# Experts phase: the router's products moved inside the first base product, one adapter copy moved ahead of chunk weights, and the down adapters' splits held until the routing weights exist

### Which function is being tuned?

```python
# B, L, D = 2 sequences per core, 112 tokens, 512; E, TOP_K, RANK, DFF = 8, 2, 8, 1376
logits = x @ W_router
scores = jax.nn.sigmoid(logits)
biased = scores + expert_bias
_, topk_idx = jax.lax.top_k(biased, TOP_K)
topk_scores = jnp.take_along_axis(scores, topk_idx, axis=-1)
topk_w = topk_scores / (topk_scores.sum(-1, keepdims=True) + 1e-08)
one_hot = jax.nn.one_hot(topk_idx, E, dtype=x.dtype)
expert_weights = (one_hot * topk_w[..., None]).sum(axis=2)
w = expert_weights[..., None]
gate = x @ W_gate + _lora(x, sA_gate, sB_gate, scale) + _expert_lora(x, A_gate, B_gate, w, scale)
up = x @ W_up + _lora(x, sA_up, sB_up, scale) + _expert_lora(x, A_up, B_up, w, scale)
hidden = jax.nn.silu(gate) * up
out = hidden @ W_down + _lora(hidden, sA_down, sB_down, scale) + _expert_lora(hidden, A_down, B_down, w, scale)
```

### What was edited?

Three moves, with no operation added or removed. TensorE runs the router's products after the gate half of `base(0)` instead of after both halves. ScalarE copies the high part of `b_up` ahead of `weights_hi(1)`, and `weights_hi(2)` comes behind the two sigmoids; on VectorE `weights_lo(2)` comes behind the router. GpSimd starts the down adapters' splits only when `w_at` is there.

```diff
@@ gpsimd
                 pool.wait_ge(b_hi, n + 1)
                 pool.tensor_tensor(lo[:, :].bitcast(FP32R), rows[:, :], hi[:, :], ALU.subtract).then_inc(adapters_split, 1)
+            pool.wait_ge(w_at, 1)
             for n, (rows, chunks) in enumerate(((P, slice(0, FC - 1)), (FR, slice(FC - 1, FC)))):
@@ scalar
                 act.activation(xs[:, :, b * S:(b + 1) * S], tokens_T(b), ACT.Copy).then_inc(xs_out, 1)
+            act.activation(b_up[0][:, :].bitcast(FP32R), pre.b_up[0][:, :], ACT.Copy).then_inc(b_hi, 1)
             weights_hi(1)
-            weights_hi(2)
             for b in range(B):
                 act.wait_ge(logits, b + 1)
                 act.wait_ge(logits_out, b + 1)
                 act.activation(score[:, b, :], tb[b][0:S, 0:E], ACT.Sigmoid).then_inc(logits_out, 1)
-            act.activation(b_up[0][:, :].bitcast(FP32R), pre.b_up[0][:, :], ACT.Copy).then_inc(b_hi, 1)
+            weights_hi(2)
             act.wait_ge(wT_done, B)
@@ tensor (base_half(c, i) is the body of base's old loop for half i; base(c) runs both)
-            base(0)
+            base_half(0, 0)
             for b in range(B):
                 pe.wait_ge(xs_out, b + 1)
                 for t in range(DT):
                     ins = pe.matmul(tb[b][0:S, 0:E], xs[:, t, b * S:(b + 1) * S], pre.w_router[:, t, :], start=t == 0, stop=t == DT - 1)
                 ins.then_inc(logits, 1)
+            base_half(0, 1)
             base(1)
@@ vector
             weights_lo(1)
-            weights_lo(2)
 
             dve.wait_ge(logits_out, B + 1)
             ...
                             hot[:, :, :].unsqueeze(3).broadcast_to([S, B, E, R])).then_inc(w_at, 1)
 
+            weights_lo(2)
             dve.wait_ge(wT_out, 1)
```

More of the change, by code:

```diff
@@ L1621, in product, with base_half @@
                 return ins
-            def base(c):
[L1625 to L1630, removed]
+            def base_half(c, i):
+                rows = rows_of(c)
+                dst, hi, lo, taken = ((gb, gate_hi, gate_lo, gs_done), (ub, up_hi, up_lo, h_done))[i]
+                if c >= BANKS:
+                    pe.wait_ge(taken, c - BANKS + 1)
+                pe.wait_ge(gu_split, 2 * c + i + 1)
+                product(dst[c % BANKS][0:rows, 0:T], [((hi_of(hi, c)[:, t, :], lo[:, t, cols_of(c)]), [x[:, t, :] for x in xnT]) for t in range(DT)], more=True)
+            def base(c):
+                for i in range(2):
+                    base_half(c, i)
             def adapters(c):
```

### Where does the old version spend its time?

How to read it: one execution, slowest core, us unless ns; L and a number is a source line. 1 busy time by engine, 2 the same in 40 slices (tenths; PEclk the granted TensorE clock), 3 DMA queues, 4 the chain that set the end, 5 groups by cost and what they waited for, 6 DMA issues and landing times. The chain is left out here.

```text
span 394.1 us, 6170 instructions; the slowest of 8 cores (390.2 to 394.1 us)
## 1 busy us (share of the span) xinstructions
PE 349.6 (89%) x2095; PEld 271.0 (69%) x2095; DVE 265.1 (67%) x634; ACT 201.4 (51%) x695; POOL 120.4 (31%) x149
## 2 busy tenths in 40 slices
PE   6698989899879998899999999998888685899996
PEld 6234444555557767687888778887777585899974
DVE  0677978788757867758675976667445279698610
ACT  1035644867636848657555956565341271485300
POOL 1035195288035534322141323212021077000000
PEclk9699999999899999999999999999999999699999
DMA  4992893000000009202510121003197070000001
GB/s 123 280 266 58 283 220 67 0 2 1 2 1 2 0 5 226 91 2 81 188 53 2 19 90 53 2 0 107 30 322 276 2 268 20 0 2 2 0 14 35
DMA packets 17170, 31.47 MB, mean 80 GB/s; under 512 B 4722, under 2 KB 5234, under 8 KB 17140
## 3 DMA queue, kind: packets, MB, share of 16 engines
q1 hardware_dynamic: 16372, 30.13, 25.7%
q10 hardware_dynamic: 768, 0.95, 1.0%
HBM read 30.56 MB, written 0.46 MB: 79 GB/s over the span
## 5 line engine op out<-in xcount | busy, mean ns | idle before, releaser
L932 POOL TENSOR_TENSOR a_msq<-a_msq,a_eps 125x4 f32<-125x4 f32 (+1 forms) x32 | 12.7, 398 | 97.0 <-ACT a_squares L959 97.0
L959 ACT ACTIVATE a_squares<-a_proj 125x128 bf16<-125x128 f32 (+1 forms) x112 | 29.6, 290 | 10.6 <-PE a_proj L1294 10.5
L934 POOL TENSOR_TENSOR a_root<-a_msq,neg_half 125x4 f32<-125x4 f32 (+1 forms) x32 | 32.6, 1018 | 2.5
L1135 DVE TENSOR_TENSOR a_probsT_lo<-a_pt,a_probsT_hi 125x336 fp32r<-125x336 f32 x31 | 15.5, 499 | 23.2 <-ACT a_probsT_hi L990 23.2
L990 ACT ACTIVATE a_probsT_hi<-a_pt 125x336 fp32r<-125x336 f32 x31 | 14.5, 468 | 29.2 <-PE a_m L1294 23.8
L652 PEld LDWEIGHTS a_pt<-ident,a_probs 112*125 112x125 f32 x96 | 14.3, 194 | 20.3 <-DVE a_probs L563 17.3
L1104 DVE TENSOR_TENSOR a_kn<-a_proj,a_root 125x512 f32<-125x512 f32 (+1 forms) x28 | 19.3, 688 | 8.1 <-POOL a_root L934 8.1
L959 ACT ACTIVATION_READ_ACCUMULATOR a_squares<-a_proj 125x1 f32 (+1 forms) x112 | 24.5, 221 | 0.0
L652 PE MATMUL a_pt<-ident,a_probs 112*125 112x112 f32 x96 | 17.5, 293 | 5.6 <-DVE a_probs L563 3.4
L981 ACT ACTIVATE a_probs<-a_s,a_nmax 112x375 f32<-112x375 f32 x32 | 19.0, 593 | 4.1 <-DVE a_nmax L1123 4.1
L1342 PE MATMUL a_pt<-ident,a_probs 112*125 112x112 f32 x93 | 16.2, 283 | 5.5 <-DVE a_probsT_lo L1135 5.5
(11 more groups left out here) (404 smaller groups left out, 1142.7 us busy)
## 6 DMA issues: line engine op xcount, KB each, us to landing
pre_wq_loaded<-in_L_xattn_Wq SPq DMA_DIRECT2D x4, 1024.0 KB, 9.8
a_wo_loaded<-in_L_xattn_Wo SPq DMA_DIRECT2D x4, 1024.0 KB, 8.6
pre_late_w_gate_loaded<-in_L_ffn_W_gate SPq DMA_DIRECT2D x1, 2752.0 KB, 13.8
pre_late_w_up_loaded<-in_L_ffn_W_up SPq DMA_DIRECT2D x1, 2752.0 KB, 21.1
f_w_down_loaded<-in_L_ffn_W_down SPq DMA_DIRECT2D x1, 2560.0 KB, 11.6
pre_wk_loaded<-in_L_xattn_Wk SPq DMA_DIRECT2D x4, 512.0 KB, 6.5
a_wv<-in_L_xattn_Wv SPq DMA_DIRECT2D x4, 512.0 KB, 4.6
a_wq<-in_L_xattn_Wq SPq DMA_DIRECT2D x1, 1024.0 KB, 14.5
```

The lines of the kernel that those rows point to most:

```text
L934: pool.tensor_tensor(root[0:rows, m % 4, :], msq[0:rows, m % 4, :], neg_half[0:rows, :].broadcast_to([rows, G]), ALU.pow).then_inc(roots, 1)
L959: ins = act.activation(squares[0:rows, m % 4, cols], unit_bank(m)[0:rows, cols], ACT.Square, scale=SCALE, accum_out=msq[0:rows, m % 4, j:j ...
L1135: dve.tensor_tensor(probsT[1][:, :, n % G, :].bitcast(FP32R), pt_bank(n)[0:KR, 0:KT * S].rearrange("p (t s) -> p t s", t=KT), probsT[0][:, ...
```

### How long did it take before?

| what | value |
|---|---|
| time, median of 3 runs | 394.8 us (394.61 to 397.58) |
| the profiled execution | 395.86 us, span of its slowest core (7) 394.1 us |
| spans of the 8 cores | 390.2 to 394.1 us |
| TensorE busy in the span | 349.6 us, 89% |
| VectorE busy in the span | 265.1 us, 67% |
| GpSimd busy in the span | 120.4 us, 31% |
| chain of waits, TensorE `product` (L1620) | 9% into `f_g`, 4% into `f_u`, 1% into `f_t` |
| granted TensorE clock, core 7, 333 to 334 us / 334 to 335 / 335 to 336 / 341 to 342 / 342 to 343 | 1.00 / 0.82 / 0.50 / 0.76 / 1.00 |
| core 7, GpSimd's six operations of the down adapters' splits | 0.78, 1.72, 0.24, 0.33, 0.61 and 1.26 us, from 330.34 to 335.41 |
| core 7, TensorE's first matmul of `base(3)` | at 342.98 us |

### What was predicted before the run?

VectorE's router chain was taken to bound 321 to 343 us; routing weights come 3.6 us earlier, part is given back, for a gain of 2.0 to 3.5 us, taken as 2.6. Predicted 392.2 us, range 390.0 to 394.6.

### Faster or slower?

Change in run time: -0.71%.

| | before | after |
|---|---|---|
| median of 20 runs | 398.0 us | 394.36 us |
| ratio after : before | | 0.9929, 95% interval 0.9905 to 0.9954 |
| the profiled execution, its slowest core | 395.86 us, core 7, 394.1 us | 397.83 us, core 0, 396.1 us |
| spans of the 8 cores | 390.2 to 394.1 us | 388.9 to 396.1 us |

What follows compares the result with a forecast made beforehand.

Steps and rivals of the forecast that it cites:

- the 5 us of idle time and the half clock behind it go: Before chunk 0's adapters: TensorE's work ends near 331.6 us, so its 5.02 us idle and the following half clock disappear.
- That the router chain bounds this stretch, and GpSimd stretches it: Between 321 and 343 us VectorE's router chain bounds; GpSimd stalls make 5.6 of its 10 us, leaving 4.3.
- That the second subtraction only changes place: GpSimd's 3.17 us subtraction falls on weights_lo(1), 1.79 us instead of 0.68; router starts near 327.9 instead of 325.9.
- What is given back behind the routing weights: From 332.3 us VectorE's 3.4 and GpSimd's 4.9 us run nearly serially; adapters near 338, base(3)'s bank free at 340.5 to 341.
- That from `base(3)` on all is as before: From base(3), its bank free near 340.5 to 341 us instead of 342.98, TensorE is the bound as before.
- its way to a slower kernel: Half clock at TensorE's waits before chunk 0's adapters and base(3) returns 2 to 3 us, plus heavier stalls: about 395.5 us.
- The starting level: Whole kernel before the change: 394.8 us, median of three runs, from which the 2.6 us gain was taken.

### Why the time fell as it did, and where the prediction was wrong

**The main cause of the gain.** VectorE computes the routing weights in a chain of twenty small operations that TensorE waits for, and some operations of VectorE on SBUF, the on-chip memory, stand still while a GpSimd operation on it runs: three of the chain took 3.03, 1.36 and 1.11 us instead of 0.17. The change makes GpSimd hold the down adapters' splits back until the routing weights exist. That takes them out of the chain, and it alone is the gain: with only this wait added to the kernel before, the last phase of the kernel took 73.3 us instead of 77.07 and the kernel 0.9913 of its time; with only the wait taken out of the changed kernel the time was that of before (1.0005 of it). The full change gave a phase of 74.09 us and 0.9929 (0.9905 to 0.9954).

**How much of it is TensorE's clock.** The gain has two parts, the idle time of TensorE and the half clock behind it. Before, TensorE stood idle for 5.0 us on every core and then ran at 1.2 GHz; from the routing weights to chunk 0's adapters it took 5.55 us (median). With the wait alone added it stood idle for 2.3 us, and six cores kept 2.4 GHz. With the wait alone taken out of the changed kernel, the weights came at 21.1 to 21.5 us on all cores. Five cores stood idle for 2.8 to 3.1 us in front of them, had the half clock there or behind them, and ended the phase at 75.99 to 77.49 us. The other three had run at half clock from 12 to 19 us, so that their TensorE was itself late: they waited for the weights 0.3 us or less, took 3.43 us to the adapters and ended at 74.33 to 74.70. The one core of the changed kernel with its half clock in the same place ended at 74.64. So the wait pays on the cores whose TensorE would stand idle and then run slowly, and the 3.0 us are a median over such cases. This division is read from the traces; the clock was not set apart by a run. The prediction's step that the 5 us of idle time and the half clock behind it go was right.

**That the router chain bounds this stretch, and GpSimd stretches it: right.** The chain took 9.95 us before and 4.36 after, against a forecast of 4.3. The cause of the stall was shown apart: with GpSimd's 3.12 us subtraction cut to 8 columns, VectorE's weight split beside it took 0.71 us instead of 3.62. The Trainium skill (SBUF — State Buffer, "Who interferes with whom") says that GpSimd and VectorE's second port share one pair of ports, taken for a whole instruction, and that a VectorE subtraction with both inputs in SBUF contends with a GpSimd operation that reads SBUF, while a reduction does not. The traces agree: before the change, on core 7, a reduction kept its 0.17 us inside the same GpSimd subtraction of 1.72 us that held the comparison behind it, with two inputs, for 1.36 us (VectorE, then GpSimd).

```profile
331.39 0.17 DVE L757 TENSOR_REDUCE f_keys<-f_hot 112x2 f32<-112x16 f32 x1
331.59 1.36 DVE L758 TENSOR_TENSOR f_hot<-f_hot,f_keys 112x16 f32<-112x16 f32 x1
```

```profile
331.20 1.72 POOL L1562 TENSOR_TENSOR pre_a_down_lo<-pre_a_down_loaded,f_a_down_hi 128x720 fp32r<-128x720 f32 x1
```

**That the second subtraction only changes place: right.** It was forecast that GpSimd's subtraction for `b_up`, started earlier, would hold the weight split in front of the router and delay the router's start by 2 us, while the chain itself ran free. The router started 1.77 us later in the phase, and the routing weights came 3.8 us earlier, against a forecast of 3.6. With ScalarE's copy put back behind the sigmoids the routing weights came at 17.65 us instead of 17.89, so the move of the copy earns nothing. Nor do the earlier logits: with the router's products put back behind the whole base product the routing weights came at 17.88.

**What is given back behind the routing weights: wrong in size.** Forecast was that VectorE's and GpSimd's 8.3 us would run nearly one after the other, so that chunk 0's adapters would start 23.8 us into the phase and `base(3)` at 26.3 to 26.8. They started at 22.58 and 24.11; TensorE waited 1.10 us for the adapters where 2.5 was forecast, and not at all before `base(3)` where 1.5 was. The mis-sized term is who waits for whom: on the traces the two engines' work overlapped more than the prediction let it. While VectorE's operations followed each other closely, it was GpSimd that stood: its cast of 0.78 us took 1.78, and a subtraction of 0.33 us took 1.95. Only one long stall of VectorE, a cast of 1.81 us, fell ahead of chunk 0's adapters, and GpSimd's last subtraction was pushed behind `base(3)`'s start. The prediction's own terms also gave less than it took: `base(3)` at 340.5 to 341 us instead of 342.98 is a gain of 2.0 to 2.5 us, while its range ran to 3.5 and its value was 2.6.

**That from `base(3)` on all is as before: wrong.** From its start to the end it took 48.4 us before and 49.98 us after on five of eight cores. On those five the 1.6 us are all TensorE's half clock: `base(4)` starts 5.08 us after `base(3)` instead of 3.45, with no wait in front of it. Two cores had the same marks up to there and no half clock, and took 48.96. Their 0.6 us are a wait that the half clock covers on the others: VectorE's split of chunk 4 took 1.79 us instead of 0.68 beside GpSimd's late subtraction, so VectorE freed the bank late, and `base(4)` started 3.93 us after `base(3)`. That reason was read from the traces and not tried apart; the same delay, 3.87 to 3.94 us, stands on every core of the other runs that hold the splits back where `base(3)` starts by 24.5 us and the clock is full. The prediction had named the half clock, but as its way to a slower kernel, and priced it at 2 to 3 us on top of heavier stalls. These two mis-sized terms had opposite signs and largely cancelled: 2.2 to 2.7 us too much given back in front of `base(3)`, 1.6 us too little behind it. That the forecast gain of 2.6 us came close to the measured 2.8 is therefore in part luck.

**The starting level: wrong, and this moved the forecast time most.** The prediction took a gain of 2.6 us from 394.8 us, the median of three runs, and named 392.2 us. The gain was 2.8 us by the ratio, but over twenty runs the kernel before had a median of 398.0 us, 3.2 above that level, and the changed one 394.36, 2.2 above the forecast. Three runs were too few for a kernel whose slowest core differs from run to run: in the profiled execution after, the slowest core lost its time ahead of the change, and began the last phase at 319.30 us where the other seven began at 311.95 to 316.43. The range, 390.0 to 394.6 us, was built from the uncertainty of the gain and had almost none for the level.

### What carries over to other kernels?

Look at GpSimd's timeline beside the serial chain on VectorE: where small operations of 0.17 us take 1 to 3 us and end with a GpSimd operation, hold that GpSimd work until the chain is over, if what it makes is needed later. Moving such work earlier only moves its price as long as VectorE has SBUF work there too. Where cores differ by several us from causes elsewhere, compare marks counted from the start of the changed stage, core by core, look for TensorE's half clock in each, and let the forecast's level have a width of its own.

### What did the runs show of the hardware?

- GpSimd can be kept out for longer than one VectorE operation. In the changed kernel its subtraction of 96 by 72 elements took 1.95 us instead of 0.33, beside four VectorE operations in a row from 341.13 to 343.02 us, all with SBUF inputs alone. In the kernel with only the wait added, a cast of 0.61 us took 2.27 in the same way.
- Size does not protect a VectorE operation: before the change a `tensor_scalar` on 112 by 2 elements took 1.11 us beside a GpSimd subtraction, while a reduction of 112 by 16, beside another such subtraction, kept its 0.17 us.
- TensorE's half clock cost something or nothing by where it fell. Some 3 us of it from the start of `base(3)` on cost 1.0 us in the changed kernel. Two cores that had it for 3.4 us ahead of `base(3)`, in the kernel with only the wait added, ended the phase at 73.37 and 73.27 us, like the six without it (73.25 to 73.33).
- TensorE's clock fell to 1.2 GHz in the changed kernel, on five of eight cores, while TensorE was at work in `base(3)`: on core 0 it fell at about 343.8 us, after a wait of 1.46 us, some 8.5 us of work, a wait of 1.10 us and about 2 us of work. Two cores with the same work and the same waits (1.46 and 1.09 us on core 2) kept 2.4 GHz. What decides between them stays open.
